# Local attention: the mask enters the bank of scores by a copy on ScalarE instead of a product on TensorE

**Trace summary.** The page is one execution under the profiler, slowest core; times in us unless marked ns, Lnnn a source line. Parts: engine busy times, 40 slices in busy tenths (PEclk is TensorE's granted clock), DMA queues, the critical chain, the costliest instruction groups (busy, mean ns, idle before and its releaser), DMA issues. The chain is left out here.

```text
span 1514.5 us, 22991 instructions
## 1 busy us (share of the span) xinstructions
PE 1326.2 (88%) x7960; PEld 1025.0 (68%) x7996; DVE 923.5 (61%) x1817; ACT 691.4 (46%) x1580; POOL 678.9 (45%) x586
## 2 busy tenths in 40 slices
PE   5799848999999999975979659889999999999898
PEld 5699733444444443455879637668889889999777
DVE  6365667766666666544956857545655545555465
ACT  3354424544445445422435224356555545555553
POOL 5556445966756756436545264453111111111153
PEclk9999958999999999985989969899999999999999
DMA  7355030000000000025244130121000000000101
GB/s 278 113 180 184 29 87 1 1 1 1 1 1 1 1 1 1 1 103 180 81 146 146 47 122 1 35 70 36 1 2 1 2 1 1 1 1 2 67 15 42
DMA packets 51272, 75.09 MB, mean 50 GB/s; under 512 B 4032, under 2 KB 42080, under 8 KB 51168
## 3 DMA queue, kind: packets, MB, share of 16 engines
q1 hardware_dynamic: 48096, 65.30, 13.1%
q0 software_dynamic: 3072, 8.39, 1.7%
HBM read 57.17 MB, written 16.52 MB: 49 GB/s over the span
## 5 line engine op out<-in xcount | busy, mean ns | idle before, releaser
L855 POOL TENSOR_TENSOR gqa_PS<-gqa_PT 128x512 f32<-128x512 f32 x128 | 160.5, 1276 | 150.2 <-ACT gqa_PT L916 92.2
L1344 POOL TENSOR_TENSOR win_E<-win_E,win_inverse 128x512 f32<-128x512 f32 x64 | 66.6, 1040 | 296.5 <-DVE win_inverse L1467 296.5
L959 DVE TENSOR_REDUCE gqa_M<-gqa_A_ps 128x2 f32<-128x1024 f32 x126 | 153.1, 1215 | 68.8 <-PE gqa_A_ps L1107 68.4
L916 ACT ACTIVATE gqa_PT<-gqa_ring 128x512 f32<-128x512 f32 x256 | 139.1, 601 | 89.6 <-PE gqa_ring L1115 83.0
L1382 ACT ACTIVATE win_E<-win_S_ps,win_negmax 128x128 f32<-128x128 f32 x256 | 90.4, 365 | 117.4 <-DVE win_negmax L1463 117.3
L1126 PE MATMUL gqa_V_ps<-gqa_PT,gqa_V 128*64 128x512 f32 x512 | 128.5, 623 | 6.2 <-DVE gqa_sumT L969 4.8
L285 POOL TENSOR_TENSOR moe_wi_l<-moe_wi_raw,moe_wi_h 128x2048 fp32r<-128x2048 f32 x16 | 74.3, 4643 | 124.8 <-ACT moe_wi_h L319 124.7
L460 DVE CAST moe_h_h<-moe_hg 128x320 fp32r<-128x320 f32 x128 | 67.0, 524 | 79.6 <-ACT moe_hg L336 79.4
L1761 POOL TENSOR_TENSOR ffn_f_l<-ffn_f,ffn_f_h 128x512 fp32r<-128x512 f32 x48 | 62.4, 1301 | 83.1 <-ACT ffn_f_h L1784 83.1
L562 PE MATMUL moe_bank<-moe_h_h,moe_wo_h 128*128 128x320 f32 x256 | 83.4, 326 | 6.9 <-DVE moe_h_l L461 6.9
L336 ACT ACTIVATE moe_hg<-moe_bank 128x320 f32<-128x320 f32 x128 | 56.0, 437 | 72.3 <-PE moe_bank L551 71.5
(11 more groups left out here) (283 smaller groups left out, 3915.0 us busy)
## 6 DMA issues: line engine op xcount, KB each, us to landing
moe_wi_raw<-in_L_ffn_wi SPq DMA_DIRECT2D x16, 1024.0 KB, 5.4
moe_wo_raw<-in_L_ffn_wo SPq DMA_DIRECT2D x16, 1024.0 KB, 8.1
moe_xg<-slots SPq DMA_DIRECT2D x16, 256.0 KB, 7.7
expert_rows<-moe_ys SPq DMA_DIRECT2D x16, 256.0 KB, 2.2
slots<-moe_h_l SPq DMA_DIRECT2D x5, 512.0 KB, 8.8
all_X<-in_L_attn_x SPq DMA_DIRECT2D x4, 512.0 KB, 5.6
win_raw<-in_L_attn_Wo SPq DMA_DIRECT2D x8, 256.0 KB, 2.9
win_raw<-in_L_attn_Wq SPq DMA_DIRECT2D x6, 256.0 KB, 2.9
```

The costliest lines, as they stand in the source:

```text
L855: nc.gpsimd.tensor_tensor(PS[:, i, f, :], PT[:, f, 2 * i, :], PT[:, f, 2 * i + 1, :], ALU.add).then_inc(s["add"], 1)
L916: nc.scalar.activation(PT[:, f, k, :], ring[:, bank_of("S", g, k, f), :], ACT.Exp, scale=SCALE).then_inc(s["ex"], 1)
L959: nc.vector.tensor_reduce(M[:, j, p, :], first_scores(g, j)[:, :, 0:L], AX.X, ALU.max).then_inc(s["mx"], 1)
L1344: nc.gpsimd.tensor_tensor(E[:, t % 2, :, :], E[:, t % 2, :, :], inverse[:, t % 2, :].unsqueeze(2).to_broadcast([P, BLK * PAIRS, KEYS]), AL ...
```

**Timings so far.**

- time, median of 3 runs: 1519.66 us (1518.89 to 1523.02)
- profiled execution: 1516.27 us
- its span: 1514.5 us
- TensorE busy (PE): 1326.2 us, 88%
- VectorE busy (DVE): 923.5 us, 61%
- ScalarE busy (ACT): 691.4 us, 46%
- GpSimd busy (POOL): 678.9 us, 45%
- exponentials of local attention, first to last start: 1000.1 to 1415.1 us

**Task.**

```python
def _local_attn(x, Wq, Wk, Wv, Wo):
    ...
    ...
    kcat = jnp.concatenate([k_prev, k], axis=2)
    vcat = jnp.concatenate([v_prev, v], axis=2)
    r = jnp.arange(WIN)[:, None]
    c = jnp.arange(2 * WIN)[None, :]
    allowed = jnp.where(c < WIN, c > r, c - WIN <= r)
    first_block = (jnp.arange(nb) == 0)[:, None, None]
    allowed = allowed[None, :, :] & ~(first_block & (c < WIN)[None])
    scores = jnp.einsum('bnqhrd,bnkhd->bnhrqk', q, kcat) * scale
    scores = jnp.where(allowed[None, :, None, None], scores, NEG)
    attn = jax.nn.softmax(scores, axis=-1)
    out = jnp.einsum('bnhrqk,bnkhd->bnqhrd', attn, vcat)
    ...
```

**Modification.** ScalarE copies the mask into the bank of step g + 2 as soon as the exponentials of step g have read that bank, and signals it with a semaphore of its own, seed. TensorE waits for seed where it waited for the exponentials, and makes the product of identity and mask only for the first two steps of all. The score products are unchanged.

```diff
--- before.py
+++ after.py
@@ -1233,7 +1233,7 @@
         C_ps = mem.ps("C_ps", [P, BLK, R, WIN])
         Y_ps = mem.ps("Y_ps", [P, NT, D])
 
-        s = {n: mem.sem(n) for n in ("whi wlo const mvs rsd xn j jh jl sc mx ex rec pn tp ph pl pv ch cl y res "
+        s = {n: mem.sem(n) for n in ("whi wlo const mvs rsd xn j jh jl sc mx ex seed rec pn tp ph pl pv ch cl y res "
                                      "met dve pool").split()}
         w_in = [mem.sem(f"w_in{i}") for i in range(2)]
         pieces = [(h, n) for h in range(NKV) for n in ("kv", "q", "o")]
@@ -1383,6 +1383,17 @@
                                                bias=negmax[:, t % 2, i:i + 1], scale=SCALE, accum_out=sums[:, t % 2, i:i + 1])
                 ins.then_inc(s["ex"], 1)
 
+            def mask_ahead(t, g):
+
+                if isinstance(g, int) and g + 2 > LAST:
+                    return
+                if isinstance(g, int) and g == 0:
+                    act.wait_ge(s["const"], 7)
+                act.wait_ge(s["ex"], g + 1)
+                nc.scalar.activation(S_ps[:, t % 2, :, :].rearrange("p i c -> p (i c)"),
+                                     mask[:, 1 if (t + 2) % NT else 0].rearrange("p n i c -> p (n i c)"), ACT.Copy
+                                     ).then_inc(s["seed"], 1)
+
             def weights_hi(g):
                 act.wait_ge(s["tp"], g + 1)
                 nc.scalar.activation(PT[0][:, :, :].rearrange("p k c -> p (k c)"),
@@ -1407,6 +1418,7 @@
                     for t in range(NT):
                         g = NG * b + NT * h + t
                         exponentials(b, t, g)
+                        mask_ahead(t, g)
                         if begun(b, h, t, 2):
                             context_hi(t, g - 2)
                         for c, i in ahead(b, h, t, 0):
@@ -1570,10 +1582,11 @@
 
                 done = KD + HEAD * (h + 1)
                 pe.wait_ge(s["jl"], NLO * b + los[done])
-                wait(pe, s["ex"], g - 1)
-                if is_first(b) and h == t == 0:
+                if is_first(b) and h == 0 and t < 2:
                     pe.wait_ge(s["const"], 7)
-                fill(S_ps[:, t % 2, :, :].rearrange("p i c -> p (i c)"), mask[:, min(t, 1)].rearrange("p n i c -> p (n i c)"))
+                    fill(S_ps[:, t % 2, :, :].rearrange("p i c -> p (i c)"), mask[:, min(t, 1)].rearrange("p n i c -> p (n i c)"))
+                else:
+                    wait(pe, s["seed"], g - 1)
                 for k in range(BLK):
                     n = BLK * t + k
                     for i in range(PAIRS):
```

**Predicted.** The prediction took TensorE as the bound where the change acts. Savings of 12.4 us less 5.3 us at changes of head and 1.2 us in four steps gave 5.9 us, so 1519.66 became 1513.8 us, range 1508.0 to 1519.0 us.

**Outcome.** The kernel now needs 1.2% more time.

The changed kernel takes 1536.16 us, median of 4 runs (1532.87 to 1545.08), against 1519.41 us of the kernel before (4 runs as well, 1518.89 to 1523.02). The ratio is 1.0117, with a 95% interval of 1.0077 to 1.0157: slower, by some 18 us.

What follows compares the result with a forecast made beforehand.

Steps and rivals of the forecast that it cites:

- 12.4 us from the removed products: On TensorE's stream: 62 of 64 products of identity and mask go, each taken as 0.2 us, saving 12.4 us.
- 5.3 us lost at 15 changes of head: Scores wait for the last q correction (slack 0.32 us): saving lost plus about 0.15 us, 15 x 0.35 = 5.3 us.
- 1.2 us in four steps of the last heads: Four steps with two projections before one step's transposes may lose 0.3 us each, 1.2 us.
- in most steps ScalarE's idle time absorbs it: On ScalarE: the added copy's shift of 0.6 us costs nothing in most steps, but not at the 15 changes of head.
- The size of the shift: On ScalarE, between exponentials and the copies feeding TensorE: the added copy, with the wait for the exponentials, shifts by 0.6 us.
- TensorE's 99.65 us of 100: Where the change acts: TensorE, busy 99.65 us of 100 at full clock, is the bound; shortening its stream shortens the stage.
- ScalarE's 55.64 us: ScalarE's busy time in the same stretch of 100 us; its idle time was to absorb the copy in most steps.
- The way to slower that was named: Later ScalarE copies stall TensorE by 0.4 us in all 62 steps, about 1532 us; slower by over 0.3%: chance 0.07.

**Why the prediction was wrong.**

The prediction was 1513.8 us, faster, by this sum: 12.4 us from the removed products, less 5.3 us lost at 15 changes of head, less 1.2 us in four steps of the last heads. The kernel takes 1536.16 us, slower by a ratio of 1.0117 (1.0077 to 1.0157).

**The main cause.** The mask copy stands in a closed chain over ScalarE and VectorE, and makes it longer than TensorE's step. The chain of a step is: maxima on VectorE, exponentials, mask copy and context copy on ScalarE, corrections on VectorE (the subtractions that make the low parts), and then the maxima of the next step. With the copy moved to the end of ScalarE's step, and nothing else changed, the kernel takes 1509.49 us (ratio to the kernel before 0.9935, 0.9914 to 0.9956): some 27 us are decided by the copy's place alone. With all mask products kept and a copy of the same size added at the place of the change, into a spare tile, the kernel takes 1540.13 us (1.0152, 1.0119 to 1.0185), so neither the write to the bank of scores nor the new semaphore is needed for the loss.

**The chain in numbers.** A step makes the scores of one tile of 128 tokens for one key head, four steps to a head. In a step in the middle of a head the changed kernel's trace reads: maxima at 1264.52, exponentials at 1265.44, mask copy at 1266.97, context copy at 1267.51, its correction on VectorE at 1268.12, next maxima at 1270.86. That is 0.92 + 1.53 + 0.54 + 0.61 + 2.74 = 6.34 us, and in the last part VectorE works without a gap. Before, the first parts of the same step took 0.91 us to the exponentials, 1.39 us from there to the context copy and 0.64 us to its correction. With the 2.74 us of VectorE's part without a gap that is a chain of 5.68 us, inside a step of 5.98 us that TensorE set (it worked without a gap from 1255.03 to 1261.01). The slack was 0.30 us. The copy put in 6.34 - 5.68 = 0.66 us, while the removed product shortened TensorE's step to 5.75 us, as the kernel without mask product and mask copy shows. So the step went to 6.34 us, and the saving of 0.23 us could not be seen.

**The step that failed: "in most steps ScalarE's idle time absorbs it".** It was said there that the mask copy would find room before the next exponentials. The idle time was real, 117.3 us before the exponentials by the page of before, but it stood behind the wait for the maxima. On VectorE the maxima stand behind four corrections (context, values, weights, q), and the first of these needs ScalarE's context copy, which the mask copy now holds back. A later context copy moves the corrections, the maxima and with them the end of ScalarE's idle time: what was read as a reserve was the chain's own waiting. The one reserve inside the chain was a gap on VectorE before the q correction, 0.30 us from start to start, where ScalarE's q copy had waited 0.53 us for TensorE's product. In the changed kernel this gap is gone. The size of the shift was nearly right, forecast at 0.6 us and 0.69 us by the trace (the context copy starts 1.03 us behind the last exponential instead of 0.34 us); where it went was wrong. Making the maxima ahead of the q correction, with the mask copy left where the change has it, brought the kernel to 1517.05 us (1.0005, 0.9976 to 1.0034), and the step in the middle of a head from 6.34 back to 5.76 us. The q correction holds VectorE for 0.60 us, and 6.34 - 0.60 = 5.74 us is inside TensorE's 5.75 us: the chain does close through VectorE's order.

**What the busy shares hid.** The prediction read TensorE's 99.65 us of 100 as the bound, which was right, and ScalarE's 55.64 us as room, which was wrong. The second chain was within 0.30 us of TensorE's step of 5.98 us, and neither engine in it was over 58% busy in the stretch from 1100 to 1200 us. The Trainium skill, Perfetto Trace Analysis, section Identifying the Most-Contended Engine, finds the bottleneck by occupancy and calls it, for Scalar and Vector, also a fair measure of how close one is to the roofline. By that measure neither of the two bounds the changed kernel, at 62.63 and 52.77 us of 100, and yet the measured steps show that the chain over both sets the time. The Trainium skill, Perfetto Trace Analysis, section Optimization Strategy, asks for the gaps on the engine and for the instruction that ends each wait. In this case's traces that reading does show the loss: TensorE's waits for the low weights are 18.8 us after and 4.7 us before.

**The size of the saving.** It was put at 0.2 us a step and 12.4 us in all. A step that TensorE sets got 0.23 us shorter (6.19 to 5.96 and 5.98 to 5.75 us), so the size was slightly low. The sum set the 0.28 us from the mask product to the second score product against a usual distance of 0.11 us between score products; without the mask product the first two are only 0.06 us apart, and 0.28 - 0.06 = 0.22 us. The sum over all steps was too high: with the mask left out after the second step the kernel gained 8.2 us by its ratio (0.9946, 0.9928 to 0.9963), since some steps gain nothing. The first step of the last head took 4.76 us before and 4.75 us without the mask, the third step of the third head 6.00 and 5.99 us.

**The changes of head.** The wait for the last q correction was forecast with a cost of 0.35 us against a kernel that keeps its saving. It came, 0.69 us long in the case read, and the last step of a head takes 7.13 us, against 6.74 us with the copy at the end of the step and 6.96 us before: a cost of 0.39 us. It is also what the reordered maxima can't mend, 7.15 us, since here TensorE waits for the correction itself: in that kernel it ends at 1263.53 + 0.68 = 1264.21 us, and the scores start at 1264.27 us. The third step of the last head, forecast with a loss of 0.3 us, went from 7.53 to 7.94 us, and 7.27 us with the copy at the end: 0.67 us lost. In heads three and four of the third sequence the losses are larger than in the second, 28.25 and 28.15 us after against 26.58 and 26.99 us before, where the second head has 26.79 against 26.25 us. The third head is the one in which VectorE also normalises the next sequence; whether that is the reason wasn't tested.

**The other side.** The way to slower that was named, a stall in every step larger than the saving, with 1532 us, is what came; it was given a chance of 0.07. It asked for a stall of 0.4 us in each step, and over the 16 steps at the full clock the changed kernel needs (110.20 - 104.03) / 16 = 0.39 us a step more than the kernel without mask product and copy. The shift of 0.6 us was already in the sum, and the slack in the steps within a head had not been measured; that should have raised this chance.

**What stays open.** The kernel with the maxima first still takes more than the one with the late copy (1517.05 against 1509.49 us). Its steps show where: 7.15 against 6.74 us at a change of head, and in the last head 5.42 against 4.77 us and 8.26 against 7.27 us. The moved correction itself may cost a part of the last (the changed kernel has 7.94 us there); this wasn't taken apart.

**What to carry to other kernels.**

In this kernel an engine that was idle for nearly half of the time had hardly any room. Before work is put on such an engine, follow its longest idle time back: what ends it, what that engine had to do first, and whether this leads back to a result of the idle engine. If it does, the idle time is no reserve, and the room is the step of the bounding engine less the sum of the chain without its gaps, here 5.98 - 5.68 = 0.30 us against a copy of 0.66 us. Work that nobody needs for two steps can go to the end of the engine's step, behind all that others wait for: the same copy there turned a loss of some 18 us into a gain of some 10 us.

**What the runs showed of the hardware.**

**The wait for ScalarE's own exponentials.** Between the exponentials and the context copy the mask copy holds ScalarE for longer than other copies do. The context copy started 1257.58 - 1257.24 = 0.34 us after the last exponential before, and 1267.51 - 1266.48 = 1.03 us after it in the changed kernel. Of the 0.69 us between, 0.54 us are the copy; the other 0.15 us come from its start, 0.49 us behind the last exponential, and the wait for the exponentials' own semaphore, which stands there, is the likely cause. VectorE's reciprocal waits for the same semaphore, and it too starts 0.49 us behind the last exponential, before (1257.73 - 1257.24) and after (1266.97 - 1266.48). With the copy at the end of the step, where the exponentials are long done, the mask copy starts 1253.24 - 1252.75 = 0.49 us behind the q copy, as close as other copies follow each other (1267.99 - 1267.51 = 0.48 us). A kernel with the wait alone taken out wasn't run.

**The place of the result.** The same copy of 128 x 512 bf16 on ScalarE took 602 ns into the bank of scores and 632 ns into the spare SBUF tile (62 copies each, medians). The Trainium skill, ScalarE: Activation LUTs, section Step-by-step: what each stage is for, calls PSUM the lower-latency destination of the two, and the traces agree, by 30 ns. In the stream nothing is gained by it: the next copy starts 0.54 us behind it in both kernels (1267.51 - 1266.97 and 1265.95 - 1265.41).
